# Sums four visits behind their batch in the narrow parts, and a fourteenth place for y

### What does this kernel compute?

```python
e = jnp.stack([tbl_0[ids[:, 0]], ..., tbl_39[ids[:, 39]]], axis=1)   # 1024 x 40 x 64
row, col = np.triu_indices(40, k=1)                                  # 780 pairs
z = jnp.einsum('bpk,epk,bpe->bp', e[:, row], L0_rec_kernel, e[:, col])
h = jnp.concatenate([z, dense_ctx], axis=1)
h = jnp.maximum(h @ W_top1 + b_top1, 0.0)
h = jnp.maximum(h @ W_top2 + b_top2, 0.0)
y = h @ W_top3
```

### What was edited?

In the two narrow parts a batch of sums falls due four visits after its last visit, not three, as in the wide part. Visits of the wide part whose halves are added first keep their six. The ring of `y` has fourteen places of 4 KB per partition instead of thirteen. `SUMS_DUE` and, through it, `turn_due` follow from these constants.

```diff
-K_RING, RAW_RING, Y_RING, PRODS, DIAG_RING = 4, 12, 13, 3, 3
+K_RING, RAW_RING, Y_RING, PRODS, DIAG_RING = 4, 12, 14, 3, 3
...
 PARTS = [(0, 256), (256, 256), (512, 512)]
-LAG = [3, 3, 4]
+LAG = [4, 4, 4]
```

### What did one profiled run look like?

How to read it: one execution, slowest core, us unless ns; L and a number is a source line. 1 busy time by engine, 2 the same in 40 slices (tenths; PEclk the granted TensorE clock), 3 DMA queues, 4 the chain that set the end, 5 groups by cost and what they waited for, 6 DMA issues and landing times.

```text
span 633.4 us, 11900 instructions
## 1 busy us (share of the span) xinstructions
PE 613.3 (97%) x4876; PEld 323.1 (51%) x4876; DVE 457.8 (72%) x413; ACT 70.7 (11%) x156; POOL 446.7 (71%) x381
## 2 busy tenths in 40 slices
PE   3899999999999999999999999999999999999997
PEld 2567767677666767677633333333333333333443
DVE  3277778778777878887787787898998999980000
ACT  0211100101112010101111011010000101001111
POOL 6777777777777777777777776596997999980000
PEclk9799999999999999999999999999999999999999
DMA  8234444344333434433642442213131321400000
GB/s 257 61 111 111 111 129 113 109 132 118 103 111 109 132 106 119 129 112 110 168 112 75 114 103 80 83 49 88 53 87 45 93 63 42 153 2 7 1 1 0
DMA packets 33076, 58.66 MB, mean 93 GB/s; under 512 B 9784, under 2 KB 9920, under 8 KB 32896
## 3 DMA queue, kind: packets, MB, share of 16 engines
q1 hardware_dynamic: 19584, 42.94, 21.9%
q0 software_dynamic: 9984, 10.24, 7.6%
q10 hardware_dynamic: 3456, 4.72, 2.7%
HBM read 52.89 MB, written 0.00 MB: 84 GB/s over the span
## 4 chain that ended last, share of the span: by engine, by line
PE 90%; POOL 4%; DVE 2%; DMA 1%; issue 1%; ACT 0%; POOLq 0%; SPq 0%; DVEq 0%
PE prod L463 51%; PE zsum L487 24%; PE prod L507 5%; POOL y L410 4%; PE turned L441 4%; PE prod L526 2%; DVE y L665 2%; PE prod L470 2%; DMA y<-hot_tables 1%; PE turned L507 1%; PE zsum L507 1%; PE turned L426 1%; PE zsum L426 1%; PE turned L526 1%; POOLq L267 0%
## 5 line engine op out<-in xcount | busy, mean ns | idle before, releaser
L665 DVE TENSOR_TENSOR y<-prod,emb 128x1024 f32<-128x1024 f32 (+1 forms) x390 | 440.9, 1190 | 96.5 <-PE prod L463 96.0
L403 POOL DMA_INDIRECT raw<-tbl,idx x312 | 295.0, 945 | 98.3 <-issue 93.9
L463 PE MATMUL prod<-emb,kw 64*128 64x256 f32 (+1 forms) x2280 | 361.4, 460 | 0.2
L463 PEld LDWEIGHTS prod<-emb,kw 64*128 64x128 f32 x2280 | 212.0, 188 | 132.8 <-issue 76.3
L410 POOL TENSOR_TENSOR y<-y 128x1024 f32<-128x1024 f32 x65 | 151.5, 2368 | 21.8 <-DVE y L665 21.8
L487 PE MATMUL zsum<-y,cst 128*32 128x256 f32 (+1 forms) x2080 | 161.8, 437 | 2.0 <-DVE y L665 1.5
L487 PEld LDWEIGHTS zsum<-y,cst 128*32 128x32 f32 x2080 | 59.9, 109 | 90.4 <-DVE y L665 43.5
L590 ACT COPY diag<-turned 64x256 f32<-64x256 f32 (+1 forms) x59 | 25.9, 439 | 314.7 <-PE turned L441 296.6
L507 PE MATMUL prod<-z,raw 128*128 128x512 f32 x72 | 31.4, 595 | 0.0
L607 ACT COPY z<-zsum 128x256 f32<-128x256 f32 (+1 forms) x21 | 9.3, 444 | 192.5 <-PE zsum L487 192.5
L441 PEld LDWEIGHTS turned<-cst,raw 128*128 128x128 f32 x156 | 16.5, 142 | 26.7 <-issue 23.6
(11 more groups left out here) (27 smaller groups left out, 45.6 us busy)
## 6 DMA issues: line engine op xcount, KB each, us to landing
kw<-kstream SPq DMA_DIRECT2D x117, 320.0 KB
raw<-tbl,idx POOLq DMA_INDIRECT x312
emb<-emb ACTq DMA_DIRECT2D x72, 64.0 KB, 2.1
raw<-w SPq DMA_DIRECT2D x1, 1600.0 KB, 6.5
y<-hot_tables SPq DMA_DIRECT2D x2, 512.0 KB, 8.4
hot_idx<-hot_ids SPq DMA_DIRECT2D x1, 512.0 KB, 5.4
w_sb<-w SPq DMA_DIRECT2D x1, 512.0 KB
z_rest<-z SPq DMA_DIRECT2D x32, 8.0 KB
```

What stands on the lines that cost most here:

```text
L403: pool.indirect_dma_start(raw[:, slot, i, EMBED * f:EMBED * (f + 1)], None, tables[field], bass.IndirectOffsetOnAxis(ap=idx[:, t, field:fi ...
L463: last = pe.matmul(acc[:, f, to], w[rows, :], emb_of[rows, kept(h, n), cols], start=True, stop=True, tile_position=(EMBED * f, 0))
L665: dve.tensor_tensor(y[:, v % Y_RING, :, used].rearrange("p f (k c) -> p f k c", k=two), prod[v % PRODS][:, :, used].rearrange("p f (k c) - ...
```

### What were the times without the change?

| | |
|---|---|
| median of three runs | 633.39 us (633.31 to 635.19) |
| profiled execution, its own time | 635.19 us |
| its span in the trace | 633.4 us |
| granted TensorE clock, mean | 0.994 |
| busy: TensorE / VectorE / GpSimd / ScalarE | 613.3 / 457.8 / 446.7 / 70.7 us |
| chain that ended last: TensorE | 90% of the span |

### What was expected?

TensorE was taken to bound the narrow parts. Waits of 1.5 us at sums, 0.9 us at diagonal products and about 1 us in loads gave at most some 3.4 us; about 1.5 us expected, so 632.0 us, range 630.2 to 634.0.

### What happened to the run time?

About level: a run takes 0.44% less time than it did.

The changed kernel takes 631.69 us (median of seven runs, 629.64 to 633.02), the kernel before 633.48 us (median of seven, 633.31 to 635.19). The ratio is 0.9956, with a 95% interval of 0.9939 to 0.9974. The medians lie 1.8 us apart (0.28%); the ratio stands for 0.44%, between 0.26% and 0.61%. The profiled execution took 633.02 us, with a span of 631.2 us and a mean granted clock of 0.997. The seven times of the kernel before fall into two groups, four from 633.3 to 633.5 us and three from 634.9 to 635.2, and its median lies in the lower one; the means lie 2.7 us apart. Each profiled execution is the longest of its seven (the changed kernel's seven spread over 3.4 us), so the two traces are compared stretch by stretch.

The account below looks back on a forecast made before the run.

Parts of the forecast that it names:

- only its true standstill can come back: Narrow parts: TensorE bounds the kernel, so the change can only give back time in which TensorE really stands still.
- the 13.1 us that weight loads of the sums show behind VectorE: Sums' weight loads: 34 waits, 0.39 us each; nearly all the gap of changing from products to sums, which stays.
- 1.5 us of waits: TensorE's own waits at the sums between 30 and 320 us, counted as possible gain.
- about 1 us hidden in the loads: Sums' weight loads: excess over sums that found y ready, 34 times 0.03, about 1 us of possible gain.
- the expected 1.5 us, from a possible 3.4: Whole kernel: waits at sums and diagonal products plus the loads' excess, at most some 3.4 us; about 1.5 us expected.
- the wait of the diagonal products: TensorE between 30 and 320 us: 0.9 us at the diagonal products, which can stay.
- The 0.2 us of slack: Steady cycle: VectorE gets one more product during the sums, about 0.2 us of slack (4.62/4 less 3.72/4).
- the product behind the sums would wait for that very y anyway: Batch's last visit: the next product reuses the place that y frees, so it goes first and sums find y finished.
- a change within 0.3%: Whole kernel: chance 0.58, against 0.32 for faster by over 0.3% and 0.10 for slower.
- the fourteenth place for y: Ring of y: only what the longer lag needs; a fuller ring gives the wide part nothing.
- the moved turns: Turns follow the visits where sums fall due; some move off the sums or close to the first product needing them.
- The way to the slower side: Moved turns: ten extra changes of work at 0.33 us and no gain give 636.5 us; slower by over 0.3%, chance 0.10.

### Why was the prediction right, and where it was mis-sized?

In the narrow parts, 512 of the 1024 examples, TensorE makes a product per visit (mostly of two steps), VectorE multiplies it into a y, and TensorE then sums the y of a batch of visits. The change lets the sums of a batch come four visits after its last visit, not three.

**Right: TensorE bounds the narrow parts, and only its true standstill can come back.** Both kernels ran the same 4876 matmuls. The main cause of the gain: with sums three visits behind, TensorE reached them before VectorE had finished the last y, or so close behind it that the switch took longer, 16 times between 45 us and the end of the narrow parts, for 2.16 us in all; with four it never did. All its waits there, from start to start of the matmuls, fell from 4.06 to 1.40 us (0.12 of the 4.06 were for ScalarE). With the longer lag alone, and the thirteen places of before, the kernel took 631.24 us against 634.39 us for the kernel before on the same chip (ratio 0.9944, 0.9929 to 0.9959). The wide part took 235.22 us before and after.

**Right: most of the 13.1 us that weight loads of the sums show behind VectorE is the bare switch.** The bare switch is what changing from products to sums costs with no wait, 0.306 us from start to start. I had set apart 1.5 us of waits and about 1 us hidden in the loads, 2.5 us together; the starts of the matmuls gave 2.16. The view of waits named only four of the 16, since a wait that ends while earlier matmuls are still counted as running shows no idle time. On this the Trainium skill, page Perfetto Trace Analysis, section Identifying the Most-Contended Engine, says that TensorE's matmul busy share is a poor measure of how near it is to its limit, because matmuls are pipelined. This trace agrees: twelve of the 16 waits, 0.42 us in all, lie where TensorE counts as busy throughout, and 1.5 us of idle time stand for 1.73 us in the other four.

**Mis-sized: the expected 1.5 us, from a possible 3.4.** Of the waits at the sums, of those at the diagonal products (the short products, of 64x64 weights, that pair fields within blocks) and of what the loads hide, some 3.4 us, I expected 1.5 back, since the wait of the diagonal products, and those after batches of five, can stay. The diagonal's stayed (1.07 us before, 1.27 after). The sums' waits, though, went entirely, and they were hardly those after batches of five (two of the 16, 0.14 us): 1.73 of the 2.16 us stood at four places where one or two of the products between a batch and its sums were visits of a single step, so that TensorE came to the sums half a visit or more early. And another 0.7 us came back between products (0.83 us of waits before, 0.13 after) and some 0.7 us, by what is left of the sum, through fewer changes of work, which the sum of the prediction did not have; 0.45 us went to a new wait for ScalarE. The narrow parts gave 2.89 us in the profiled executions, twice the expected size. The 0.2 us of slack that I worked out from the steady cycle, four visits of products and sums, showed nowhere in that cycle: its products, sums and y took 3.73, 1.94 and 4.62 us after the change, against 3.72, 1.94 and 4.62.

**The wait did not simply vanish everywhere.** The argument was that the product behind the sums would wait for that very y anyway, since it reuses the place that this y frees, so that it can as well go first. At the ends of both narrow parts this is what happened: 0.50 us at the sums became 0.53 us at the diagonal product. What returned the time was the standstill elsewhere: of the two waits of 0.37 us, where a short diagonal product now goes ahead of the sums, 0.10 us each was left.

**That the time was met so closely is partly luck.** I predicted 632.0 us and the kernel takes 631.69, 1.8 us less than before by the medians, although the narrow parts gave 2.9. The medians understate the gain: the means of the same seven runs each lie 2.7 us apart. In the two profiled executions, 635.19 and 633.02 us, the opening up to visit 20 also took 0.7 us of the gain back, for reasons of its own (below). Of the chances, I gave most to a change within 0.3%; the medians say 0.28%, the ratio 0.44%, with an interval from 0.26% to 0.61%, so the more likely reading is a gain of over 0.3%, to which I gave 0.32.

**Right: the fourteenth place for y is not what helps.** It is not even what the longer lag needs, as I had put it: with thirteen places the kernel took 631.24 us, with fourteen 631.69, and from 45 to 320 us VectorE's waits name products only.

**Right to hold the moved turns for no threat, and they are no help either.** Turns, TensorE's transposes of gathered rows, are tied to the sums, and the change moved three of them forward. With these three put back the kernel took 631.03 us (ratio 0.9949, 0.9934 to 0.9963); moved alone, without the longer lag, 634.58 us (0.9999, 0.9987 to 1.0011). The way to the slower side, ten extra changes of work, did not come about: there were two less, 128 against 130. (Ten at 0.33 us on 633.4 would have made 636.7 us, not the 636.5 that I gave.)

**Nothing more lies in that direction.** With sums five visits behind the kernel took 631.95 us against the same 634.39 us (0.9961, 0.9946 to 0.9975). Once a product that needs the same y stands ahead of the sums, no wait for VectorE is left at the sums.

### What carries over to other kernels?

Where an engine alternates, in program order, work whose results another engine takes up with work that needs that engine's newest result, put the second one step further behind than the ring that already limits the first (four visits here, with three places for products); then it waits for nothing that the first would not have waited for anyway. Here a further visit gained nothing (631.95 us with five, 631.69 with four). Size such a gain at the irregular places, short steps and ends of parts, not in the steady cycle: here 1.73 of 2.16 us stood at four such places, and a switch in the steady cycle changed by 0.03 us at most. And measure the standstill of a pipelined engine by the time between starts against its bare step, not by its idle time.

### What did the runs show of the hardware that was not expected?

The granted clock of TensorE falls to half, 1.2 GHz, once near the start of each of the six profiled executions, and when and for how long it does so differs. In the kernel before the low stretch came early, from 22.1 to 28.9 us; these are its windows and the changed kernel's from 20 to 30 and 30 to 45 us (start and end, length, busy time of the engines, granted clock, share of the DMA engines, GB/s):

```profile
20.00:30.00 10.00, 7.84 (x36) 5.05 (x38) 3.63 (x4) 3.67 (x11) 7.56 (x9) 0.66 0.15 31
30.00:45.00 15.00, 15.00 (x164) 9.92 (x164) 11.16 (x12) 1.86 (x6) 11.34 (x13) 1.00 0.39 114
```

```profile
20.00:30.00 10.00, 8.05 (x64) 5.88 (x64) 5.78 (x6) 3.22 (x9) 7.56 (x9) 1.00 0.27 70
30.00:45.00 15.00, 12.70 (x130) 7.96 (x128) 8.49 (x9) 1.37 (x4) 11.34 (x13) 0.89 0.32 87
```

In the changed kernel TensorE ran at 2.4 GHz through the first window, was 3.4 us ahead at the y of visit 8, came to a turn before its rows had been gathered, stood, and only then, from 37.6 us, had its low stretch:

```profile
36.93 0.41 PE L441 MATMUL turned<-cst,raw 128*128 128x128 f32 x2 [2.30 <-DMA raw<-tbl,idx]
```

So being ahead gained TensorE little in this opening: GpSimd's gathers, 7.56 us of busy time in every 10, set when the turn could run, and they hold 56.3% of the chain of work up to 40 us. With the three moved turns put back, which leaves the order of work up to visit 20 as it is in the changed kernel, the low stretch fell early and short (granted clock 0.83 from 20 to 30 us, 1.00 from 30 to 45 us), and visit 20 came at 50.09 us, against 52.42 here. These 2.3 us are as large as the effect of the change, and they are a difference between executions, not between programs. The low stretch alone does not settle it: with the moved turns alone it came late (from 37.2 us), and visit 20 at 51.68 us, against 51.71 us for the kernel before, where it came early. The Trainium skill, page TensorE: Matmul & The Clock Gate, part 1, says that how much work falls into the slow stretch at a kernel's start varies between runs of one and the same kernel; here only one execution of each kernel has a trace, which leaves open how much of the spread of 3.4 us over the seven runs of the changed kernel is due to it.

Second, a new wait of 0.38 us (0.45 from start to start) stood close to the border to the wide part, between the last two groups of sums of the second narrow part: ScalarE saved `zsum` late, 6.43 us after its work before, because it was issuing transfers of `emb` (timeline of the changed kernel, 306 to 322 us):

```profile
310.28 6.36 ACTq L575 DMA_DIRECT2D emb<-emb  x8
...
316.68 0.37 ACT L607 COPY z<-zsum 128x256 f32<-128x256 f32 x1 [6.43 <-issue]
317.11 0.58 PEld L487 LDWEIGHTS zsum<-y,cst 128*32 128x32 f32 x12 [1.21 <-ACT z L607]
317.11 1.06 PE L487 MATMUL zsum<-y,cst 128*32 128x256 f32 x12 [0.38 <-ACT z L607]
```

How long the eight issues took differed: 5.01 us in the kernel before and 5.06 with the moved turns put back, and there TensorE did not wait for the saving; 6.07 and 5.98 us with thirteen places and with five visits of lag, and there it waited 0.17 and 0.42 us from start to start. So the longer lag alone does not bring this wait; why the issues took longer in some executions stays open.
